# A two-layer graph kernel: permutation in two fp32 planes, row one-hots split between VectorE and ScalarE, ranking of three bins in one word

### What is the reference?

```python
h = emb; acc = emb
for _ in range(2):
    h = segment_sum(adj_val[:, None] * h[adj_col], adj_row, num_segments=12501)
    acc = acc + h
graph = acc / 3
combined = graph[items] + item_features[items]
# gated sum of `combined` over each session's 50 items -> sess
scores = 12.0 * l2norm(sess) @ l2norm(graph).T            # (1024, 12501)
```

### What was edited?

The permutation has two fp32 products for each edge column (index and value) where it had two fp16 and three bf16 ones; its one-hot of tiles is fp32. ScalarE makes the scaled operands, but for the index in chunk 0 and in each fourth unit, which VectorE makes. In the first layer, for chunks 0 to 3, VectorE compares the rows of a whole quad in one bf16 operation (`make_hits`) and ScalarE scales the four tiles by their values (`scale_hits`); `make_hot` remains for chunk 4 and for the second layer. Ranking packs three bins into a word (17 groups in place of 49 bins), with the bases picked in 51 steps. `TURN`/`MIX` go from 16/20 to 12/12, ranking is spread over the last 12 quads, and the tables that the engines read hold 16 bits an entry. ScalarE's first-layer program now follows `merged` as well.

```diff
-TURN = 16
+TURN = 12
-MIX = 20
+MIX = 12
+SPREAD = 12
+LEAD = 8
...
-            rounds = min(TG[k] // W // TURN, CHUNKS[k + 1] // PW // MIX) if k + 1 < K else TG[k] // W // TURN
+            more = units[k + 1] if k + 1 < K else 0
+            rounds = min(QUADS[k] // TURN, more // MIX) if more else QUADS[k] // TURN
             def one(i):
                 for h in range(TURN):
                     apply_turn(k, i * TURN, h)
-                    if k + 1 < K:
+                    if more:
                         for u in range(h * MIX // TURN, (h + 1) * MIX // TURN):
                             perm_turn(k + 1, i * MIX, u)
...
 # VectorE: ranking
-                for b in range(NB):
-                    ins = dve.tensor_scalar(oh2[:, b, :], binb[e, 0:c], iota_r[e, b:b + 1], None, ALU.is_equal)
+                for g in range(GB):
+                    ins = dve.tensor_scalar(oh2[:, g, :], word[e, 0:c], float(g), None, ALU.is_equal)
...
-                link(dve.tensor_tensor_scan(seen[e, 0:NB * c], ones_f[e, 0:1].to_broadcast([EP, NB * c]),
-                                            oh[e, 0:NB * c], 0.0, ALU.mult, ALU.add))
+                for i, (a, b) in enumerate(LOTS):
+                    w = (b - a) * c
+                    mine = seen[e, i % 2, 0:w]
...
+                    link(dve.tensor_tensor_scan(mine, ones_f[e, 0:1].to_broadcast([EP, w]), ohw[e, 0:w], 0.0,
+                                                ALU.mult, ALU.add))
...
 # VectorE: one unit of the permutation
                 for u in range(PW):
-                    dve.tensor_scalar(oht[e, n, u, 0:cap], iota_t[e, 0:cap], tf[e, bass.ds(at0 + u, 1)], None,
-                                      ALU.is_equal)
-
-                dve.wait_ge(s_q, made)
-                dve.tensor_tensor(ohi[e, n, 0:P, :], ohq[e, n], each(lo), ALU.mult)
-                if k == 0:
-                    dve.tensor_tensor(ohv[e, n, 0:P, :], ohq[e, n], each(v1), ALU.mult)
-                dve.tensor_tensor(ohi[e, n, P:2 * P, :], ohq[e, n], each(hi), ALU.mult).then_inc(s_pd, 1)
+                    ins = dve.tensor_scalar(oht[e, n, u, 0:cap], iota_tf[e, 0:cap], tf[e, bass.ds(at0 + u, 1)],
+                                            None, ALU.is_equal)
+                if vector_index(k, n):
+                    dve.wait_ge(s_q, made)
+                    ins = dve.tensor_tensor(prod[e, n, :, 0, :].rearrange("p u q -> p q u"), ohq[e, n], each(idxf),
+                                            ALU.mult)
+                ins.then_inc(s_pd, 1)
...
 # VectorE: the quads
+            def make_hits(k, t, n):
+                rows_of = row_b[:, bass.ds(t, W)].unsqueeze(1).to_broadcast([P, R, W])
+                dve.tensor_tensor(hit[:, n], iota_rw[:], rows_of, ALU.is_equal).then_inc(s_hit, 1)
...
+                if k < K - 1 and ahead:
+                    dve.wait_ge(s_scaled_hit, mm_base[k] + i + h + 1)
+                    make_hits(k, t + 2 * W, n)
                 dve.wait_ge(s_mm, mm_base[k] + i + h + 1)
                 for u in range(W):
...
-                    if ahead:
+                    if k >= K - 1 and ahead:
                         last = make_hot(t + 2 * W + u, n, u)
...
 # TensorE: one unit of the permutation, after its two waits
                 for u in range(PW):
                     o = oht[0:EP, n, u, 0:cap]
-                    for m in range(2):
-                        pe.matmul(ps_idx[:, 0:cap], ohi[0:EP, n, m * P:m * P + P, u], o,
-                                  start=False, stop=False, skip_group_check=True)
-                    for m in range(3):
-                        ins = pe.matmul(ps_val[:, 0:cap], ohv[0:EP, n, m * P:m * P + P, u], o,
-                                        start=False, stop=False, skip_group_check=True)
+                    pe.matmul(ps_idx[:, 0:cap], prod[0:EP, n, u, 0, :], o, start=False, stop=False,
+                              skip_group_check=True)
+                    ins = pe.matmul(ps_val[:, 0:cap], prod[0:EP, n, u, 1, :], o, start=False, stop=False,
+                                    skip_group_check=True)
                 ins.then_inc(s_pm, 1)
...
 # TensorE: a quad waits for its one-hots
-                pe.wait_ge(s_hot, mm_base[ph] + at + i + h + 1)
+                if ph < K - 1:
+                    pe.wait_ge(s_scaled_hit, mm_base[ph] + i + h + 1)
+                else:
+                    pe.wait_ge(s_hot, mm_base[ph] - mm_base[K - 1] + at + i + h + 1)
...
 # ScalarE
+            def perm_turn(k, first, u):
+                n, e = u % PR, slice(0, EP)
+                act.wait_ge(s_q, unit_base[k] + first + u + 1)
+                for c in range(PW):
+                    at = bass.ds(first * PW + (u * PW + c), 1)
+                    for m, v in enumerate((idxf, valf)):
+                        if m == 0 and vector_index(k, n):
                             continue
+                        ins = act.activation(prod[e, n, c, m, :], ohq[e, n, :, c], ACT.Copy, scale=v[e, at])
                 ins.then_inc(s_pa, 1)
+            def scale_hits(k, q, t, n):
+                act.wait_ge(s_hit, mm_base[k] + q + 1)
+                wait(act, s_mm, mm_base[k] + q - 1)
+                for u in range(W):
+                    ins = act.activation(hot[:, n, u, :], hit[:, n, :, u], ACT.Copy, scale=val_s[:, bass.ds(t + u, 1)])
+                ins.then_inc(s_scaled_hit, 1)
+            def apply_turn(k, i, h):
+                if not (isinstance(i, int) and i + h + 2 >= phases[k]):
+                    scale_hits(k, i + (h + 2), i * W + (TILE0[k] + (h + 2) * W), h % 2)
...
-            for k in range(K):
-                rank(k)
-                loop(act, CHUNKS[k] // PTURN, lambda i: [perm_turn(k, i, h) for h in range(PR)])
+            for k in range(K - 1):
+                for n in range(2):
+                    scale_hits(k, n, TILE0[k] + n * W, n)
+                merged(act, k, apply_turn, perm_turn, lambda k: None, rank_first, pick_ahead, lambda k: None)
```

More of the change, by code:

```diff
@@ L35 @@
 FULL, LAST = N // P, N % P
-BG = 7
+DG = 3
+GB = -(-NB // DG)
+NBP = DG * GB
+LOTS = [(0, 6), (6, 12), (12, 17)]
+GP = max(b - a for a, b in LOTS)
+PB = GB
 CHUNKS = [240] * 5
-assert sum(CHUNKS) == EC and NB % BG == 0
+assert sum(CHUNKS) == EC and max(CHUNKS) < 256 and LOTS[-1][1] == GB
 W = 4
@@ L66 @@
 QUADS = [c // W for c in CAPS]
-LW = 8
+LW = 2
 STEP = 4
@@ L131, in build @@
         CPAD = CMAX + AHEAD * PW
-        v1, v2, v3, tf, t0, t1, pk = (view(CPAD, [CPAD], F32 if n < 4 else I32) for n in range(7))
-        lo, hi, qf = (view(CPAD // 2, [CPAD], dt) for dt in (F16, F16, BF16))
+        idxf, valf, tf, t0, t1, pk = (view(CPAD, [CPAD], F32 if n < 3 else I32) for n in range(6))
+        qf = view(CPAD // 2, [CPAD], BF16)
         r1 = view(CMAX, [CMAX], F32)
         binb = view(CMAX // 2, [CMAX], BF16)
-        vb = view(CMAX // 2, [CMAX], BF16)
-        oh = view(CMAX * NB // 2, [NB * CMAX], BF16)
-        cnt_at = top[0]
-        seen = view(CMAX * NB // 2, [NB * CMAX], F16, at=cnt_at)
-        picked = view(BG * CMAX, [BG, CMAX], F32, at=cnt_at + CMAX * NB // 2)
-        oht = view(PR * PW * CAPMAX // 2, [PR, PW, CAPMAX], BF16)
+        oh = view(CMAX * GB // 2, [GB * CMAX], BF16)
+        word, upper1, upper2, weight = (view(CMAX // 2, [CMAX], BF16) for _ in range(4))
+        unit = view(CMAX, [CMAX], F32)
+        byte = view(CMAX, [CMAX], I32)
+        pick_at = top[0]
+        oht = view(PR * PW * CAPMAX, [PR, PW, CAPMAX], F32)
+        cnt_at = top[0]
+        prod = view(PR * PW * 2 * P, [PR, PW, 2, P], F32)
+        seen = view(2 * GP * CMAX, [2, GP * CMAX], F32, at=cnt_at)
+        ohw = view(CMAX * GP // 2, [GP * CMAX], BF16, at=cnt_at + 2 * GP * CMAX)
+        picked = view(PB * CMAX, [PB, CMAX], F32, at=pick_at)
+        picked_b = view(PB * CMAX, [PB, 2 * CMAX], BF16, at=pick_at)
+        assert PB * CMAX <= PR * PW * CAPMAX and 2 * GP * CMAX + GP * CMAX // 2 <= PR * PW * 2 * P
         ohq = view(PR * PW * P // 2, [PR, P, PW], BF16)
-        ohi = view(PR * PW * 2 * P // 2, [PR, 2 * P, PW], F16)
-        ohv = view(PR * PW * 3 * P // 2, [PR, 3 * P, PW], BF16)
         slot_f = view(CAPMAX, [CAPMAX], F32, at=cnt_at)
@@ L189, in build @@
         assert max(top[0], layers) <= WORDS
[L192 to L197, removed]
+        tiles_i = sb("tiles_i", [P, NBP], I32)
+        tiles_f = sb("tiles_f", [P, NBP], F32)
+        tiles_inc = sb("tiles_inc", [P, NBP], F32)
+        base = sb("base", [P, NBP], F32)
+        upto = sb("upto", [P, NBP], F32)
+        hist = sb("hist", [P, NBP], F32)
+        base_i = sb("base_i", [P, NBP], I32)
+        base_h = sb("base_h", [P, NBP, 2], BF16)
+        base_w = base_h[:].rearrange("p a h -> p (a h)").bitcast(F32)
         past = sb("past", [P, QT, NB - 1], F32)
@@ L203, in build @@
         tile_of = sb("tile_of", [P, QT], F32)
-        tab = sb("tab", [1, TPAD], I32)
-        tab_s = sb("tab_s", [1, TPAD], I32)
+        tab = sb("tab", [1, TPAD], U16)
```

(142 more changed lines are left out.)

112 lines of the change are left out of this document (50 added, 62 removed).

### What did one profiled run look like?

The page is one execution under the profiler, slowest core; times in us unless marked ns, Lnnn a source line. Parts: engine busy times, 40 slices in busy tenths (PEclk is TensorE's granted clock), DMA queues, the critical chain, the costliest instruction groups (busy, mean ns, idle before and its releaser), DMA issues.

```text
span 4341.5 us, 84098 instructions
## 1 busy us (share of the span) xinstructions
PE 3111.5 (72%) x20541; PEld 2682.7 (62%) x20542; DVE 3371.9 (78%) x10606; ACT 1532.6 (35%) x4535; POOL 2825.0 (65%) x2771
## 2 busy tenths in 40 slices
PE   5959957994898499765566666656655654688888
PEld 4949957884888489765455555555555553454444
DVE  7979998999899899976777777777666666465665
ACT  5939915980795199200000000000000003454543
POOL 0067666667666757677677777777777776776640
PEclk9979988997999799998778888888888887898999
DMA  0011111111111111141431111111111114489983
GB/s 10 0 30 48 44 41 35 43 40 40 40 42 44 35 38 44 46 118 53 117 94 52 53 52 53 53 53 53 52 53 53 53 52 95 52 118 121 132 130 146
DMA packets 150575, 263.21 MB, mean 61 GB/s; under 512 B 48655, under 2 KB 101182, under 8 KB 145182
## 3 DMA queue, kind: packets, MB, share of 16 engines
q0 software_dynamic: 88000, 180.40, 21.1%
q1 hardware_dynamic: 7074, 51.86, 2.9%
q10 hardware_dynamic: 55228, 27.70, 2.3%
HBM read 195.73 MB, written 64.05 MB: 60 GB/s over the span
## 4 chain that ended last, share of the span: by engine, by line
POOL 33%; DVE 22%; issue 19%; PE 14%; DMA 6%; DVEq 3%; POOLq 1%; ACT 1%; ACTq 0%; SPq 0%
POOL arena L521 29%; DVE arena L749 6%; DMA scores<-arena 4%; POOL arena L537 4%; PE ps_app L1086 3%; PE ps_val L1048 3%; DVE arena L587 3%; DVE arena L717 3%; DVE arena L672 3%; PE ps_rank L1022 2%; PE ps_idx L1045 2%; DVE arena L679 2%; DMA arena<-combined_rows,idx 1%; PE ps_app L1130 1%; DVE arena L583 1%
## 5 line engine op out<-in xcount | busy, mean ns | idle before, releaser
L1086 PE MATMUL ps_app<-arena 128*128 x11520 | 1660.5, 305 | 821.5 <-SPq L442 375.0
L1086 PEld LDWEIGHTS ps_app<-arena 128*128 128x128 f32 x11520 | 1549.9, 216 | 928.6 <-issue 925.8
L521 POOL DMA_INDIRECT arena<-in_emb,arena x1175 | 1292.7, 1100 | 805.9 <-issue 346.3
L749 DVE TENSOR_TENSOR arena<-arena,ps_app 128x256 f32 x2880 | 1190.2, 413 | 486.7 <-PE ps_app L1086 465.7
L521 POOL DMA_INDIRECT arena<-h_rows,arena x1175 | 1134.6, 966 | 376.1 <-issue 374.9
L717 DVE TENSOR_SCALAR arena<-iota_r,arena 128x256 f32<-128x256 f32 x2880 | 1197.8, 417 | 119.0 <-issue 108.5
L1233 ACT ACTIVATE arena<-arena 125x128 bf16<-125x128 bf16 x3360 | 1061.9, 569 | 132.8 <-DVE arena L670 132.5
L1288 ACT ACTIVATE arena<-arena 128x128 f32 x70 | 20.6, 295 | 1870.1 <-ACTq L1281 1868.7
L1048 PE MATMUL ps_val<-arena 125*128 125x288 bf16 x3600 | 642.1, 287 | 0.0
L537 POOL DMA_INDIRECT arena<-combined_rows,idx x400 | 388.4, 971 | 190.4 <-issue 116.1
L1045 PE MATMUL ps_idx<-arena 125*128 125x288 bf16 x2400 | 495.9, 288 | 19.6 <-ACT arena L1233 19.4
(11 more groups left out here) (196 smaller groups left out, 2290.7 us busy)
## 6 DMA issues: line engine op xcount, KB each, us to landing
scores<-arena SPq DMA_DIRECT2D x32, 1280.0 KB, 22.6
arena<-in_emb,arena POOLq DMA_INDIRECT x1175, 2.5
arena<-h_rows,arena POOLq DMA_INDIRECT x1175, 2.5
scores<-arena SPq DMA_DIRECT2D x8, 1130.5 KB, 18.6
arena<-combined_rows,idx POOLq DMA_INDIRECT x400, 13.4
h_rows<-arena ACTq DMA_DIRECT2D x7, 896.0 KB
combined_rows<-arena ACTq DMA_DIRECT2D x7, 896.0 KB, 5.0
arena<-in_emb ACTq DMA_DIRECT2D x6, 896.0 KB
```

Source lines behind the costliest of these rows:

```text
L521: pool.indirect_dma_start(out=gath[:, at:at + D], out_offset=None, in_=table[:, :], in_offset=bass.IndirectOffsetOnAxis(ap=idx_s[:, TG0[k] ...
L749: ins = dve.tensor_tensor(part, part, ps_app[n][:, u, :], ALU.add)
L1086: ins = pe.matmul(ps_app[b][:, u, r * P:r * P + P], hot[:, b, u, r * P:r * P + P], gath[:, bass.ds(offs[u], D)], start=True, stop=True)
```

### How long did it take before?

| what | value |
|---|---|
| median of three runs | 4347.57 us |
| profiled execution, its own time | 4343.28 us |
| its span | 4341.5 us |
| TensorE busy (matmul) | 3111.5 us, 72% |
| VectorE busy | 3371.9 us, 78% |
| ScalarE busy | 1532.6 us, 35% |
| GpSimd busy | 2825.0 us, 65% |
| chain that ended last, shares of the span | POOL 33%, DVE 22%, issue 19%, PE 14%, DMA 6% |

### What was expected?

The prediction took engines taking turns in the first layer's mixed stages, through waits between TensorE and ScalarE, as what decides. It summed 4347 + 1424 + 85 - 93 - 35 = 5728 us and said 5700, from 5400 to 5950.

### Did it help?

Run time went up by 42.3%.

The changed kernel takes 6182.61 us (median of four runs, 6178.42 to 6184.1) against 4345.94 us for the kernel before: a ratio of 1.4226, 95% interval 1.4201 to 1.4251. It is 1837 us slower and lies above the predicted range. The profiled execution has a span of 6181.6 us.

What follows compares the result with a forecast made beforehand.

Steps and rivals of the forecast that it cites:

- a ring of waits through ScalarE: First layer, mixed stages: TensorE and ScalarE wait for each other and take turns, 356 us more in each of four chunks, +1424 us.
- the size of a unit on TensorE: Mixed stages: a unit's eight fp32 products of 288 columns cost, by the quad's rate, 4.0 to 4.4 us.
- The scaling, the operands and the quad: Mixed turn: ScalarE scales hits in 1.7 us and makes a unit's operands in 2.3 us; TensorE does a quad in 1.95 us.
- the priced turn: Mixed stages: quad, scaling, operands and unit in sequence, with handovers, take about 10.2 us; 60 of them take 612 us.
- The smaller terms: First layer outside the mixed stages: +85 us for the first permutation, -93 for three tails, -35 for rankings and layer end.
- The first permutation: Start of the first layer: 156 us becomes some 240, bound by TensorE, +85 us.
- The three stretches between the mixed stages: First layer, the three tails: packed ranking shortens each by about 31 us, -93 us.
- The first two rankings and the end of the layer: First layer: these together give some 35 us back.
- The second layer and the sessions: After the first layer: they keep their work, so nothing is counted there.
- The milder rival: Mixed stages: if ScalarE got ahead, TensorE alone sets about 6 us a turn, time some 4750 us; no separate chance given.

### Why was the prediction right in its direction and too low in its size?

**The main cause, forecast and shown: a ring of waits through ScalarE.** In the mixed stages of the first layer TensorE alternates a quad (four tiles of one chunk applied) with a unit (four edge columns of the next chunk's permutation). The change gives ScalarE two jobs in each turn, and in its program the scaling of quad h+2, which needs the buffer of quad h and so waits for TensorE to finish that quad, stands ahead of the operands that TensorE needs for unit h, right after the same quad. The prediction read this ring from the change and said that the engines would take turns. The trace shows 240 waits of ScalarE for a quad, 8.55 us on average (2053.0 us), and TensorE idle for some 4.2 us in each turn: 748 us of a mixed stage, less 497 busy, over 60 turns. The four mixed stages took 2975 us where they had taken 1033, and 936 of these 1942 us are idle time of TensorE; for the other half it is at work for longer. Making the operands ahead of the scaling on ScalarE, with no work added or removed, brought the kernel from 6182.61 to 4569.74 us: 1613 of the 1837 us that the change cost. Giving the row one-hots back to VectorE, so that ScalarE waits for no quad, brought it to 4549.98 us.

**The step that failed: the size of a unit on TensorE.** The prediction priced the unit's eight fp32 products at 4.0 to 4.4 us, by the rate of the quads in the kernel before, and the turn at 10.2 us, so +1424 us over the four stages and 5728 us in all; the kernel took some 455 us more. The scaling, the operands and the quad came out as priced: 1.67, 2.49 and 1.95 us in one turn, with the idle time at 4.5 us. The unit did not. A mixed stage has 497 us of TensorE over 60 turns, 8.3 us a turn; less 1.95 for the quad, the unit is about 6.3 us. The turn is 748/60 = 12.5 us and the four stages cost +1942 us, 518 more than forecast. The missing term is the clock: the idle time that the prediction itself put in each turn let TensorE's granted clock fall, to 0.77 over the stage where it had been 0.98, and the unit's products ran 0.97 us apart until it rose again and then 0.48: a unit with six slow products took 7.00 us, one with three 5.42. Filling the idle time with products of zeros, with the ring left as it was, gave a granted clock of 1.00, units of 3.96 us, 10.1 us a turn and 5630.24 us, 552 us less than the change as it is and close to the forecast. So the priced turn was that of an engine at full clock, and the measured turn that of an engine that waits.

The rows for this were at hand. In the trace of the kernel before, TensorE has a granted clock of 0.83 in a stretch where it is busy for 77 of 144 us, and 0.98 where it is busy for 245 of 258. A forecast that puts idle time into TensorE's turn has to price the rest of the turn at both levels.

The Trainium skill's page "TensorE: Matmul & The Clock Gate", section "HAM oscillation — how this bites in real kernels", describes a loop in which TensorE waits for a DMA in each pass and starts each burst of products at the lower level. This trace agrees, with a wait for ScalarE in place of the DMA: in each of five turns that follow one another the products are some 0.97 us apart at the start of the unit and 0.48 us at its end.

**The smaller terms missed by some 60 us together, to the other side.** The first permutation was put at +85 us and cost +91 (244 against 153), bound by TensorE's fp32 products, as forecast. The three stretches between the mixed stages were put at 31 us less each by packed ranking and gave 125 in all (296 against 421); each of them also does 12 quads where it did 24, so how much of this is the ranking is not shown. The first two rankings and the end of the layer were put at 35 us less and gave 68 (32 and 36). The second layer and the sessions, counted as nothing, took 2215 us against 2214.

**The milder rival was right about what lies under the ring.** If ScalarE got ahead, TensorE alone was to set some 6 us a turn, and the kernel to take some 4750 us. With the operands made ahead of the scaling the turn is 5.68 us, with TensorE busy in 340.89 of 341 us of a mixed stage, and the kernel takes 4569.74 us, still 1.051 times as long as before. Two fp32 products a column cost TensorE more than five 16-bit ones: the 60 units of the first permutation keep it busy for 237 us against 151, both at a granted clock of 0.98. With the value product of each column left out as well, the kernel takes 4276.59 us, less than before. So the change has a second cost, some 220 us, that the ring covers: it takes work from VectorE and ScalarE and gives it to the engine that was just as full. The traces divide it, by the spans of their profiled executions: with the operands made ahead of the scaling, the first permutation ends 68 us later than in the kernel before, the four chunks behind it take 190 us more, and the rest 29 us less.

**What stays open.** Whether products in 16 bits again, with ScalarE's steps in the better order, would bring the kernel below its time before was not tried. Nor was the packed ranking by itself.

### What carries over to other kernels?

When an engine serves two streams in one turn, follow its program in order: a wait in the first job holds back the second, and if the second feeds the engine that the first waits for, the two engines alternate and no longer overlap. Put the job that waits for the other engine behind the one that the other engine needs next. And before work is moved off two engines onto a third, price the turn for each engine: here TensorE stood at 0.95, VectorE at 0.94 and ScalarE at 0.89 of the stage, so relieving two of them could gain little. And idle time put into TensorE's turn cost twice here: 936 us of waiting, and 552 us that came back when products of zeros filled the wait, since the work behind it had run at the lower clock.

### What did the runs show of the hardware?

More work made the kernel faster: 6600 products whose results nobody reads, put into TensorE's idle time of the changed kernel, took 552 us off (6182.61 to 5630.24). The level of the clock changes within a turn: with 4.49 us idle before a unit, six of its eight products started 0.95 to 1.09 us ahead of the next, and the last 0.48 us; in the following turn, with 4.50 us idle, three were slow and five fast. In a turn with the idle time filled but for 0.86 us, all eight started 0.48 to 0.56 us ahead of the next. A mean granted clock of 0.77 over a stage thus stood for quads at the full level (1.95 us) and units that began at the lower one and ended at the full one.
